# Decoder block on one core: the gates of blocks 2 and 3 leave the scan, the spread keys are made once and copied by DMA, the value bias is added on VectorE

### What does this kernel compute?

```
x: (2, 1024, 256); ctx: (2, 64, 256); 64 states; 16 heads of 16

u    = x @ W_in + b_in
gate = sigmoid(x @ W_gate + b_gate)
h_t  = h_(t-1) @ A + u_t @ Bm                 # a scan over 1024 steps
y    = (h @ C.T + u @ D.T) * gate
x    = layernorm(x + y @ W_out + b_out)

Q = x @ Wq + bq;  K = ctx @ Wk + bk;  V = ctx @ Wv + bv
x    = layernorm(x + softmax(Q K.T / 4) V @ Wo + bo)       # 16 heads, 64 keys

# 8 experts; each takes its 256 tokens of highest probability
x    = layernorm(x + sum over e of G_e * (silu(x_e @ W_up + b_up) @ W_down + b_down))
```

### Which lines change?

The eight gate products are numbered 2n + c for block n. Before, gates 0 to 3 stand in halves behind the eight steps and gates 4 to 7 behind the first four carries. After, gate 0 stands behind steps 0 and 6, gate 1 behind step 7 and carry 4, gate 2 behind carries 5 and 6, gate 3 between the y products of blocks 0 and 1, gates 4 and 5 in unit -1, gates 6 and 7 in units 2 and 3. The y products of blocks 2 and 3 go from units -1 and 2 to units 1 and 5. The sixteen "ks" products and their evictions are gone: the keys of "kt" are masked by head half, split into high and low on ScalarE and GpSimd, and twelve DMAs spread them to the row groups of KS. The values come two carries earlier, and their bias is added by VectorE as it moves them out of PSUM. The copies of the block inputs of blocks 0 and 1 (X1) have a place of their own, since the XL data of blocks 2 and 3 are read for longer.

```diff
@@ -157,7 +155,8 @@
         assert end_of["X2T"] <= end_of["HU"]
         PT1 = place("PT1", [P, PR, BLK], F32)
-        X1 = [place(f"X1_{r}", [P, KC, BLK], F32, offset_of["XL"] + 8192 + 4096 * r) for r in range(2)]
+        X1 = [place(f"X1_{n}", [P, KC, BLK], F32, offset_of["PT1"] + 4096 * n if n < 2 else
+                    offset_of["XL"] + 8192 + 4096 * (n - 2)) for n in range(NB)]
         G = place("G", [P, NB, KC, BLK], F32)
...
@@ -316,40 +316,42 @@
         product("ctx", 1)
         product("w1", 7)
+        STEP_GATES = {0: [(0, 0)], 6: [(0, 1)], 7: [(1, 0)]}
+        CARRY_GATES = {4: [(1, 1)], 5: [(2, 0)], 6: [(2, 1)]}
+        GATE_UNITS = {-1: (4, 5), 2: (6,), 3: (7,)}
+        GATE_BANKS = (2, 3, 2, 3, 2, 3, 4, 5)
         POWER_AT = {i: POWERS[3 + i] for i in range(1, 6)}
         for i in range(L):
             product(("step", i), 6 + i % 2)
-            if i % 2 == 0:
-                product(("gate", i // 2), 2 + (i // 2) % 2)
+            for q, half in STEP_GATES.get(i, ()):
+                if half == 0:
+                    product(("gate", q), GATE_BANKS[q])
             if i in POWER_AT:
                 product(("pw", POWER_AT[i]), 4)
                 if POWER_AT[i] < 256:
                     product(("tw", POWER_AT[i]), 5)
 
-        GATE_AT = {k: L // 2 + k for k in range(4)}
         KT_AT = {0: 0, 1: 1}
-        V_AT = {4: 0, 5: 1}
-        KS_AT = [(), (), (0,), (1,), (2, 3), (4, 5), (6, 7)]
-        KS_HALF_AT = {4: 0, 6: 1}
+        V_AT = {2: 0, 3: 1}
         for k in range(len(LEVELS)):
             product(("carry", k), 6 + k % 2)
-            if k in GATE_AT:
-                product(("gate", GATE_AT[k]), 2 + GATE_AT[k] % 2)
+            for q, half in CARRY_GATES.get(k, ()):
+                if half == 0:
+                    product(("gate", q), GATE_BANKS[q])
             if k in KT_AT:
                 product(("kt", KT_AT[k]), KT_AT[k])
             if k in V_AT:
                 product(("v", V_AT[k]), 4 + V_AT[k])
-            for j in KS_AT[k]:
-                product(("ks", j), j % 2)
         for q in range(4):
             product(("cor", q), 6 + q % 2)
-        Y_UNIT = {2: -1, 3: 2}
+        Y_UNIT = {2: 1, 3: 5}
 
         def y_products(n):
             for c in range(KC):
                 product(("y", n, c), 2 + c)
 
         y_products(0)
+        product(("gate", 3), GATE_BANKS[3])
         y_products(1)
...
@@ -362,6 +364,8 @@
                 if g == Y_UNIT[n]:
                     y_products(n)
+            for q in GATE_UNITS.get(g, ()):
+                product(("gate", q), GATE_BANKS[q])
             for half in range(2):
...
@@ -554,9 +556,17 @@
                         .then_inc(bias2_in, 16)
 
-            sp.wait_ge(ks_made, 1)
+            sp.wait_ge(sel_made, 1)
             for b in range(B):
                 sp.dma_start(KS[KQ:P, :, b, :].bitcast(F32), SEL[:].bitcast(F32)).then_inc(sel_in, 16)
+
+            sp.wait_ge(kh_made, 1)
+            sp.wait_ge(kl_made, 1)
+            for q in range(PR // KC):
+                for k, src in enumerate((kh_s, kl_s, kh_s)):
+                    sp.dma_start(KS[32 * k:32 * k + 32].rearrange("p (c q) b n -> p c q (b n)", c=KC)[:, :, q, :].bitcast(F32),
+                                 src[32 * q:32 * q + 32].rearrange("p c b h s -> p c (b h s)").bitcast(F32))\
+                        .then_inc(ks_in, 16)
 
...
@@ -711,12 +721,10 @@
 
             pool.wait_ge(km_made, 4)
-            for part in range(2):
-                js = slice(part * PR // 2, (part + 1) * PR // 2)
-                pool.wait_ge(ks_hi, part + 1)
-                pool.tensor_tensor(KS[32:64, js], ksf_s[32:64, js].rearrange("p j b h k -> p j b (h k)"),
-                                   KS[32:64, js].bitcast(F32), ALU.subtract).then_inc(ks_made, 1)
-                pool.wait_ge(ks_made, part + 2)
+            pool.wait_ge(kh_made, 1)
+            pool.tensor_tensor(kl_s[:], kf_s[:], kh_s[:].bitcast(F32), ALU.subtract).then_inc(kl_made, 1)
+            pool.wait_ge(kl_made, 1)
+
             def scale(k, width=1, shifted=True):
...
@@ -844,33 +852,31 @@
                 if i == 0:
                     act.wait_ge(bias1_in, 16 * 3)
-                if i % 2 == 1:
-                    gate_out(i // 2)
-            act.wait_ge(kv_in, 128)
-            act.wait_ge(head_masks, 2)
+                for q, half in STEP_GATES.get(i, ()):
+                    if half == 1:
+                        gate_out(q)
+            act.wait_ge(kv_in, 80)
+            act.wait_ge(head_masks, 1)
             for k in range(len(LEVELS)):
-                if k in GATE_AT:
-                    gate_out(GATE_AT[k])
+                for q, half in CARRY_GATES.get(k, ()):
+                    if half == 1:
+                        gate_out(q)
                 if k in KT_AT:
                     c = KT_AT[k]
                     wait_filled(act, ("kt", c))
                     act.activation(kt_s[:, c], bank[c][:, 0:B * SE], ACT.Identity, bias=bk_c[:, c:c + 1])\
                         .then_inc(moved[c], 1)
-                for j in KS_AT[k]:
-
-                    wait_filled(act, ("ks", j))
-                    got = bank_of(("ks", j))[0:KQ, 0:B * SE].rearrange("p (b s) -> p b s", b=B)
+                if k == 2:
+                    wait_moved(act, ("kt", 0))
+                    wait_moved(act, ("kt", 1))
+                    got = kt_s[:].rearrange("p c (b s) -> p c b s", b=B)
                     for h in range(2):
-                        last = act.activation(ksf_s[0:KQ, j, :, h, :], got, ACT.Identity,
-                                              bias=bk3h[0:KQ, h, j:j + 1], scale=half_mask[0:KQ, h:h + 1])
-                    last.then_inc(sem_moved(("ks", j)), 1)
-                if k in KS_HALF_AT:
-                    part = KS_HALF_AT[k]
-                    js = slice(part * PR // 2, (part + 1) * PR // 2)
-                    wait_moved(act, ("ks", js.stop - 1))
-                    wait_moved(act, ("ks", js.stop - 2))
-                    act.activation(KS[0:KQ, js], ksf_s[0:KQ, js].rearrange("p j b h k -> p j b (h k)"), ACT.Copy)\
-                        .then_inc(ks_hi, 1)
+                        act.activation(kf_s[:, :, :, h, :], got, ACT.Copy, scale=half_mask[:, h:h + 1])\
+                            .then_inc(kf_made, 1)
+                if k == 3:
+                    act.wait_ge(kf_made, 2)
+                    act.activation(kh_s[:], kf_s[:], ACT.Copy).then_inc(kh_made, 1)
+            gate_out(3)
 
...
@@ -882,8 +888,11 @@
 
                 if j == 0 and m == 0:
-                    act.wait_ge(ks_made, 3)
+                    act.wait_ge(ks_in, KS_IN)
                     act.wait_ge(km_made, 4)
+                if j == 0 and m == 1:
+                    wait_filled(act, ("q", 0, KC - 1))
+                    wait_filled(act, ("q", 1, KC - 1))
                 if j == 0 and m >= 2:
...
@@ -893,14 +902,16 @@
                 n = block_of(g, "x1t")
                 if n is not None:
-                    r = n % 2
                     for c in range(KC):
                         wait_filled(act, ("x1t", n, c))
                         if n >= 2:
-                            wait_filled(act, ("q", n - 2, KC - 1))
-                        act.activation(X1[r][:, c], bank[c][:], ACT.Copy).then_inc(moved[c], 1)
+                            wait_filled(act, ("gate", 2 * n))
+                            wait_filled(act, ("gate", 2 * n + 1))
+                        act.activation(X1[n][:, c], bank[c][:], ACT.Copy).then_inc(moved[c], 1)
                 if live(g - 1, "z1"):
                     normalise(1, g - 1 - LAG["z1"])
+                for q in GATE_UNITS.get(g, ()):
+                    gate_out(q)
                 for half in range(2):
...
@@ -1130,11 +1141,11 @@
                 pe.matmul(o[0:NS, 0:B * CH], ab_s[:], hu4[:, :, i, :], start=True, stop=True)\
                     .then_inc(sem_filled(("step", i)), 1)
-                gate_half(i // 2, i % 2)
+                for q, half in STEP_GATES.get(i, ()):
+                    gate_half(q, half)
                 if i in POWER_AT:
                     power(POWER_AT[i])
 
-            pe.wait_ge(wk3_made, 1)
             for k, d in enumerate(LEVELS):
...
@@ -1145,9 +1156,8 @@
                 pe.matmul(o[0:NS, 0:B * (CH - d)], own, HS[:, :, 1:1 + CH - d], start=True, stop=True)\
                     .then_inc(sem_filled(("carry", k)), 1)
-                if k in GATE_AT:
-                    for half in range(2):
-                        gate_half(GATE_AT[k], half)
+                for q, half in CARRY_GATES.get(k, ()):
+                    gate_half(q, half)
                 if k in KT_AT:
...
@@ -1160,16 +1170,9 @@
                     o = turn(("v", b))
                     for c in range(KC):
-                        pe.matmul(o[:, 0:D], ctd_s[:, c, b].rearrange("p r s -> p (r s)"), wv_s[:, c, :],
-                                  start=(c == 0), stop=False)
```

(60 more changed lines are left out.)

### Where does the old version spend its time?

How to read it: one execution, slowest core, us unless ns; L and a number is a source line. 1 busy time by engine, 2 the same in 40 slices (tenths; PEclk the granted TensorE clock), 3 DMA queues, 4 the chain that set the end, 5 groups by cost and what they waited for, 6 DMA issues and landing times.

```text
span 338.6 us, 4860 instructions
## 1 busy us (share of the span) xinstructions
PE 246.6 (73%) x1567; PEld 197.5 (58%) x1567; DVE 191.2 (56%) x595; ACT 153.2 (45%) x292; POOL 155.3 (46%) x206
## 2 busy tenths in 40 slices
PE   2989999979877889999998310013489999999200
PEld 2755566545553666999997100012489999999200
DVE  2344564757776643884677377775034365765163
ACT  3453247043475642656522254030076787874015
POOL 5495042355544120455422129501779885453333
PEclk9999999999999985999999655555599999999855
DMA  6931000002545360642000099930431846533276
GB/s 197 269 47 33 0 1 4 0 0 69 119 97 137 85 151 0 129 105 48 1 3 2 3 288 379 384 100 0 110 107 51 224 110 131 128 44 42 31 247 248
DMA packets 33404, 34.93 MB, mean 103 GB/s; under 512 B 10979, under 2 KB 25700, under 8 KB 33124
## 3 DMA queue, kind: packets, MB, share of 16 engines
q1 hardware_dynamic: 29956, 30.29, 31.6%
q0 software_dynamic: 3072, 4.26, 7.3%
q10 hardware_dynamic: 352, 0.07, 0.1%
HBM read 18.03 MB, written 8.45 MB: 78 GB/s over the span
## 4 chain that ended last, share of the span: by engine, by line
PE 62%; DVE 16%; ACT 7%; DMA 5%; issue 5%; POOL 4%; SPq 0%; ACTq 0%; DVEq 0%; POOLq 0%
PE bank L1043 13%; PE bank L1273 8%; PE bank L1425 7%; PE bank L1223 5%; DVE junk L1724 4%; PE bank L1122 4%; PE bank L1260 3%; PE bank L1206 2%; PE bank L1072 2%; POOL rstd L725 2%; PE bank L1236 2%; DMA Y<-summed_rows 2%; PE bank L1194 2%; ACT bank L995 2%; PE bank L1216 1%
## 5 line engine op out<-in xcount | busy, mean ns | idle before, releaser
L724 POOL TENSOR_SCALAR var_eps<-mean_var 128x1 f32<-128x1 f32 (+1 forms) x36 | 8.3, 230 | 79.4 <-DVE mean_var L1602 79.0
L790 POOL DMA_INDIRECT summed_rows<-OUT,idx x16 | 26.4, 1650 | 22.1 <-DMA summed_rows<-OUT,idx 11.0
L1273 PEld LDWEIGHTS bank<-VB,PT 128*128 128x128 f32 x256 | 34.0, 199 | 2.1 <-issue 0.4
L1273 PE MATMUL bank<-VB,PT 128*128 128x34 f32 x256 | 32.6, 275 | 0.0
L1043 PE MATMUL bank<-FTH,WUH 128*128 128x256 f32 x96 | 28.4, 296 | 2.7 <-DVE FTL L1832 2.7
L1043 PE MATMUL bank<-FTL,WUH 128*128 128x256 f32 x96 | 27.6, 287 | 0.0
L1043 PE MATMUL bank<-FTH,WUL 128*128 128x256 f32 x96 | 27.5, 287 | 0.0
L1609 DVE TENSOR_REDUCE NMF<-bank 128x8 f32<-128x512 f32 x32 | 21.8, 681 | 8.7 <-PE bank L1236 8.6
L779 POOL DMA_INDIRECT XG<-routed_rows,idx x16 | 15.5, 967 | 23.5 <-DVE idx L1792 18.9
L995 ACT ACTIVATE bank<-bank,b_up_c 128x256 f32<-128x256 f32 (+1 forms) x48 | 19.5, 447 | 14.0 <-PE bank L1043 14.0
L1425 PE MATMUL bank<-WDH,MH 128*128 128x256 f32 x80 | 23.0, 288 | 1.4 <-DVE ML L1816 1.4
(11 more groups left out here) (291 smaller groups left out, 721.3 us busy)
## 6 DMA issues: line engine op xcount, KB each, us to landing
WDR<-in_L_ffn_W_down SPq DMA_DIRECT2D x8, 640.0 KB
QS<-QH SPq DMA_DIRECT2D x32, 128.0 KB, 3.2
WUR<-in_L_ffn_W_up SPq DMA_DIRECT2D x4, 682.0 KB, 5.5
routed_rows<-X SPq DMA_DIRECT2D x2, 1056.0 KB, 11.2
X<-in_x SPq DMA_DIRECT2D x4, 512.0 KB, 5.7
QS<-QL SPq DMA_DIRECT2D x16, 128.0 KB, 2.9
summed_rows<-X SPq DMA_DIRECT2D x2, 1024.0 KB, 9.6
Y<-summed_rows SPq DMA_DIRECT2D x8, 256.0 KB, 5.2
```

Source lines behind the costliest of these rows:

```text
L790: pool.indirect_dma_start(summed, bass.IndirectOffsetOnAxis(ap=idx[:, 2 * e + h:2 * e + h + 1].bitcast(U32), axis=0), OUT[:, (2 * e + h) % ...
L1273: last = pe.matmul(o[:, j * 34:(j + 1) * 34], PT[m % 2][:, j, s * P:(s + 1) * P], VB[:, m // 2, j].rearrange("p h d -> p (h d)"), start=Tr ...
```

### How long did it take before?

| | us |
|---|---|
| median of 3 runs | 334.85 |
| lowest, highest | 333.87, 337.83 |
| profiled execution, its time | 340.39 |
| its span in the trace | 338.6 |

### What was predicted before the run?

TensorE was taken to bound the steps and carries until the recurrence becomes the limit; 3.0 + 6.7 - 2.35 - 1.7 - 1.6 = 4 us saved gave 330.7 us, between 326.5 and 335.

### Did it help?

| | before | after |
|---|---|---|
| median of 10 runs each, us | 337.60 | 341.29 |
| lowest, highest | 333.87, 347.08 | 340.11, 344.14 |
| profiled execution, its time | 340.39 | 335.94 |
| its span in the trace | 338.6 | 334.1 |

Medians are those of all timed runs, while the ratios compare only runs within 1.5% of the fastest run of their kernel. The median of before is that of ten runs, where the first three had given 334.85.

What follows compares the result with a forecast made beforehand.

Steps and rivals of the forecast that it cites:

- the recurrence itself: Steps and carries: a small matmul, then an addition on VectorE; the limit once enough TensorE work is taken out.
- a dip of the clock: Strongest way to a slower time: TensorE's clock falls on the attention's denser first units, some 337 us; no separate chance given.
- The steps: Steps 1 to 5 lose half a gate each; period 1.25 us against 1.84, 3.0 us saved.
- The carries: Four gates and the key products leave, three half gates come: about 12.0 us instead of 18.7, 6.7 us saved.
- VectorE's masks: In the carries, built between the second and third additions, 3.7 us apart; that piece becomes the limit.
- What was given back: Costs after the carries: 2.35 us before the first mixer tile, 1.7 us in later units, 1.6 us two units later.
- Gate 3 ahead of the first mixer tile: Before the first mixer tile: the gate plus its PSUM bank's wait for VectorE, 1.6 + 0.75 = 2.35 us.
- Gates 4 and 5: During the layer norm wait: 3.2 us replace a y product of 1.9 us, and nearly fit.
- The gates and y products in the following units: Gates 6 and 7 and a displaced y product cost 1.7 us; that y product about 1.6 us two units later.
- The twelve DMAs of the keys: The spread keys arrive long before the first scores, so these are off the path.

### Why was the prediction wrong?

**The main cause.** Moving gates and keys out of the carries left TensorE idle for 3.7 us, between the second carry's values and the third carry's addition on VectorE, and during that wait or right behind it its clock falls from 2.4 to 1.2 GHz. In one trace the clock came back after 3.4 us; in another of the same kernel it stayed down for 19 us behind the wait, so that fourteen small matmuls took 6.23 us instead of 3.35. Over 22 runs the changed kernel spent a median of 98 us at the lower level, the kernel before 84. With twelve useless matmuls put into the idle stretch, the changed kernel took 335.8 us instead of 341.3; with the masks that made the stretch moved to a later unit, 330.4 us.

**The sum had no term for the clock.** Its terms were durations at 2.4 GHz, and it took less work on TensorE for less time. The step that failed is the last half of "work taken out there shortens the path, until the recurrence itself becomes the limit": beyond that limit TensorE idles, and what it does next then costs up to twice as much. The prediction added up to 4 us saved. With half the time at 1.2 GHz taken off the spans, an estimate, the changed kernel is 3.6 us shorter (290.2 against 293.8 us); the clock took that back and as much again, 14 us more at half speed. The prediction did name a dip of the clock as its rival, at 337 us, but on the denser stretch of the first units of the attention, where no trace has one (65 to 110 us); it came on the thinned one.

**The steps: right.** 3.0 us were forecast; the first trace has 10.5 us where before had 14.0, 3.5 saved. The period of a step was 1.22 us, against 1.25 forecast.

**The carries: wrong in size.** 12.0 us were forecast; the first trace has 15.1, so that 3.5 us were saved and not 6.7. Of the 3.1 us too many 1.3 are the dip of the clock: with the idle stretch filled by matmuls the carries took 13.8. The rest is the masks. The prediction took VectorE's masks at their duration in the kernel before, 3.7 us from one carry addition to the next; they took 5.35 us. The keys come earlier now, and GpSimd's five multiplications and subtractions run back to back in this time, where in the kernel before they were two pairs with a pause. The same mask instruction took 1.06 us before, 1.28 us after, and 0.28 us when done later with GpSimd idle. With only the gates and y products moved, GpSimd's four multiplications ran beside the masks but its subtraction did not: that mask took 0.27 us, and the additions lay 4.35 us apart. So 1.0 of the 5.35 us goes with the subtraction. The Trainium skill, "SBUF — State Buffer", section "SBUF: two separate sides", says that VectorE and GpSimd share a pair of ports, and that one of them holds the pair for a whole instruction while the other is blocked, where the VectorE operation runs in a two-port mode or has two inputs in SBUF. No run shows in which mode these masks run; the durations fit it, as the masks end with GpSimd's operations, to within 0.1 us.

**What was given back: right, but it was all of the gain in the steps and more.** Gate 3 ahead of the first mixer tile cost 2.4 us (9.44 against 7.07), as forecast. Gates 4 and 5 fit beside the layer norm: 8.3 us before and after. The gates and y products in the following units cost 3.6 us (29.8 against 26.2), 3.3 forecast. That is 6.0 us given back for 3.5 saved in the steps, so the whole gain hung on the carries. The twelve DMAs of the keys were never waited for.

**The two parts.** With only the gates and y products moved, the kernel took 343.6 us beside 338.3 for the one before; with only the keys and values changed, 337.0 beside 337.6. Taken apart by the same estimate, the gates' part makes the path 1.5 us longer and costs 4 us of clock, and the keys' part makes it 3.6 us shorter and costs 3 us of clock, behind a wait of 2.1 us that it has at a later carry. So the move of the gates did most of the harm and brought nothing by itself; with the masks too out of the carries, these take 9.8 us, and both parts together are 7.1 us faster than the kernel before. Whether the keys' part alone would gain as much from that was not run. The gates alone were run four times, so their share is the least certain.

**What stays open.** Why the clock stays down for 3.4 us in one run and 19 us in another is not settled: the wait before it is 3.68 and 3.69 us, and the work behind it the same. The Trainium skill, "TensorE: Matmul & The Clock Gate", part 1, says that the clock is gated by TensorE's recent activity, and that the gate's timing isn't tied to the kernel's start, so that one kernel behaves differently from run to run; that fits the spread seen here, but no run shows it by itself. The clock also fell later, between 113 and 143 us, in six of the eight traces, for 3.4 to 27 us; the waits of TensorE ahead of these dips were of 1.1 and 1.4 us, and the same waits were in a trace without a dip there. No run took them away, and much of the spread within each kernel may come from them. The profiled execution had the short dip, 335.9 us, and misled in that: the timed runs lay at 340.1 to 344.1.

### What carries over to other kernels?

Taking work off a busy TensorE can lose more than it gains where it opens a wait, here one of 3.7 us: look for what another engine does between two links of the chain (here masks that nothing read for about 150 us more), and move that first. Compare the granted clock of all runs, not the one trace; where a kernel is slower than its schedule, filler matmuls in the suspected gap (here twelve) tell in one experiment whether the clock is the reason. Read a hidden engine's durations as those of its company: the same small operation on VectorE took 0.28 us with GpSimd idle and 1.28 us beside GpSimd's subtraction.

### What did the runs show of the hardware?

- Behind a wait of 3.7 us in the carries TensorE ran at 1.2 GHz for 3.4 or 19 us with the same work; while it was low the work was back to back (busy for 19.1 of 19.1 us), much of it matmuls on 64 of the 128 rows, and that did not bring the clock back at once.
- In the kernel with only the gates and y products moved the wait was of 3.1 us, and the clock was low for 6.8 us.
- Twelve extra matmuls of 128x512 (3.11 us) in that wait shortened the kernel by 5.4 us, and the clock stayed at 2.4 GHz there (13.9 of 15.1 us busy, against 11.4).
- One of VectorE's operations on 128x8 elements took 1.00 us beside GpSimd's (128x512) and 0.22 us alone; one on 128x128 took 1.28 us beside them, and 0.27 or 0.28 us without.
- In the attention the clock fell for 3.4 to 27 us in six of eight traces, behind waits of 1.1 and 1.4 us.
